# Reordering the ticks of a mixture-of-experts stage: hidden products at the end of a tick, outputs between the two turnings, and a shorter chain for the quantisation scales

### What does this kernel compute?

```python
def qgroup(w):
    shp = w.shape
    w2 = w.reshape(-1, GS)                       # GS = 128
    wmax = jnp.max(w2, -1, keepdims=True)
    wmin = jnp.min(w2, -1, keepdims=True)
    scales = jnp.clip(wmax - wmin, 1e-05, None) / QMAX       # QMAX = 15
    base = jnp.clip(jnp.round(-wmin / scales), 0.0, QMAX)
    wq = (jnp.clip(jnp.round(w2 / scales) + base, 0.0, QMAX) - base) * scales
    return wq.reshape(shp)
...
tv, ti = jax.lax.top_k(probs, TOPK)              # TOPK = 2
tv = tv / jnp.sum(tv, axis=-1, keepdims=True)
...
for e in range(E):                               # E = 8
    up = jax.nn.silu(hn @ qgroup(w1[e]).T) * (hn @ qgroup(w3[e]).T)
    moe = moe + rw[:, e:e + 1] * (up @ qgroup(w2[e]).T)
return h + moe.reshape(B, S, D)
```

### What was edited?

In each tick TensorE now does first turning, output product, second turning, turning of up, hidden product. A pass's hidden products begin in the tick four after its first tile, one earlier than before, and the sorted rows are turned one tick earlier. ScalarE begins a tick with silu of the pair whose hidden product ended the tick before, and copies up after the w2 part. VectorE gates after the maximum, adds the outputs in the same tick's second half, and takes the minimum in one operation. The scales of two tiles are made in six operations in place of seven: the clipping and the rounding of the base are folded into others.

```diff
-HIDDEN_AT, OUTPUT_AT = 5, 6
-GATE_AT = (6, 6, 6, 6, 6, 6, 6, 0)
-ROWS_AT, SHARES_AT = 5, 2
+HIDDEN_AT, OUTPUT_AT = 4, 6
+GATE_AT = (6, 6, 6, 6, 6, 6, 6, 6)
+ROWS_AT, SHARES_AT = 4, 2
...
-SCALE_PARTS = 7
+SCALE_PARTS = 6
...
                 elif part == 3:
-                    dve.scalar_tensor_tensor(base, lo, -1.0, inv, ALU.mult, ALU.mult).then_inc(scale_step, 1)
+                    dve.scalar_tensor_tensor(base, lo, 0.0, inv, ALU.min, ALU.mult).then_inc(scale_step, 1)
                 elif part == 4:
-                    dve.tensor_scalar(base, base, ROUND, ROUND, ALU.add, ALU.subtract).then_inc(scale_step, 1)
-                elif part == 5:
-                    dve.tensor_scalar(base, base, 0.0, 15.0, ALU.max, ALU.min).then_inc(scale_step, 1)
+                    dve.tensor_scalar(shift, base, -15.0, ROUND_UP, ALU.max, ALU.subtract).then_inc(scale_step, 1)
                 else:
-                    dve.tensor_scalar(shift, base, ROUND_UP, -1.0, ALU.add, ALU.mult).then_inc(scales_ready, 1)
+                    dve.tensor_scalar(base, shift, ROUND_UP, -1.0, ALU.add, ALU.mult).then_inc(scales_ready, 1)
...
             def first_half(tick):
-                pair = pair_at(OUTPUT_AT + 1, tick)
-                if pair is not None:
-                    add_pair(pair)
                 part_of_scales(tick, 0)
                 extreme(tick + STATS, HI, ALU.max)
                 part_of_scales(tick, 1)
+                pair = pair_at(HIDDEN_AT + 1, tick)
+                if pair is not None:
+                    gate(pair)
...
                 part_of_scales(tick, 3)
-                pair = pair_at(HIDDEN_AT, tick)
-                if pair is None:
-                    extreme(tick + STATS, LO, ALU.min)
-                else:
-                    at = GATE_AT[pair % PAIRS]
-                    if at > 0:
-                        extreme(tick + STATS, LO, ALU.min, slice(0, at))
-                    gate(pair)
-                    if at < BLK:
-                        extreme(tick + STATS, LO, ALU.min, slice(at, BLK))
+                pair = pair_at(OUTPUT_AT, tick)
+                if pair is not None:
+                    add_pair(pair)
+                extreme(tick + STATS, LO, ALU.min)
                 part_of_scales(tick, 4)
                 if live(tick + SCALE_LAG):
                     own_clip(tick + SCALE_LAG)
                 part_of_scales(tick, 5)
-                part_of_scales(tick, 6)
...
             for tick in range(1, TICKS[-1] + 1):
+                pair = pair_at(HIDDEN_AT + 1, tick)
+                if pair is not None:
+                    silu_pair(pair)
                 if live(tick + SCALE_LAG):
                     scale_blocks(tick + SCALE_LAG, range(0, 4))
                 if live(tick):
                     w13_unit(tick)
+                if live(tick + SCALE_LAG):
+                    scale_blocks(tick + SCALE_LAG, range(4, 8))
+                if live(tick):
+                    w2_unit(tick)
                 pair = pair_at(HIDDEN_AT + 1, tick)
                 if pair is not None:
                     up_pair(pair)
-                if live(tick + SCALE_LAG):
-                    scale_blocks(tick + SCALE_LAG, range(4, 8))
-                pair = pair_at(HIDDEN_AT, tick)
-                if pair is not None:
-                    silu_pair(pair)
-                if live(tick):
-                    w2_unit(tick)
...
                 if live(tick):
                     turn_unit(tick, 0)
+                pair = pair_at(OUTPUT_AT, tick)
+                if pair is not None:
+                    output(pair)
+                if live(tick):
+                    turn_unit(tick, 1)
                 pair = pair_at(HIDDEN_AT + 1, tick)
                 if pair is not None:
                     turn_up(pair)
                 pair = pair_at(HIDDEN_AT, tick)
                 if pair is not None:
                     hidden(pair)
-                if live(tick):
-                    turn_unit(tick, 1)
-                pair = pair_at(OUTPUT_AT, tick)
-                if pair is not None:
-                    output(pair)
```

### What does the profiler show before the change?

How to read it: one execution, slowest core, us unless ns; L and a number is a source line. 1 busy time by engine, 2 the same in 40 slices (tenths; PEclk the granted TensorE clock), 3 DMA queues, 4 the chain that set the end, 5 groups by cost and what they waited for, 6 DMA issues and landing times.

```text
span 1484.9 us, 26519 instructions
## 1 busy us (share of the span) xinstructions
PE 1320.3 (89%) x7536; PEld 936.7 (63%) x7536; DVE 1160.1 (78%) x2506; ACT 1045.8 (70%) x2621; POOL 864.6 (58%) x1747
## 2 busy tenths in 40 slices
PE   7898688799788878995799999999999999999993
PEld 3565355477445534854577777777777777777772
DVE  2686266788635547868999999999999999999833
ACT  1675365577345524736699999999999999999930
POOL 1355144366222302326778988778888888888852
PEclk9999899899899989996799999999999999999997
DMA  9020441443010000223534534333333333333114
GB/s 332 25 91 2 137 149 47 132 127 128 1 57 16 1 8 0 86 86 108 183 116 119 118 119 127 115 121 128 116 120 129 111 125 128 111 125 128 44 43 149
DMA packets 64982, 148.78 MB, mean 100 GB/s; under 512 B 11280, under 2 KB 34320, under 8 KB 64720
## 3 DMA queue, kind: packets, MB, share of 16 engines
q1 hardware_dynamic: 62752, 141.11, 29.3%
q0 software_dynamic: 2096, 6.04, 1.1%
HBM read 136.11 MB, written 11.02 MB: 99 GB/s over the span
## 4 chain that ended last, share of the span: by engine, by line
DVE 26%; PE 8%; ACT 8%; POOL 7%; issue 6%; DMA 0%; DVEq 0%; SPq 0%; POOLq 0%; ACTq 0%
DVE scales L1153 15%; POOL moe_tile L863 5%; ACT moe_tile L851 5%; PE moe_psH L1832 3%; DVE wT L857 2%; DVE oT_all L1588 2%; PE moe_psY L1851 2%; PE moe_psY L1866 1%; DVE moe_tile L857 1%; ACT moe_weights L1687 1%; POOL wT L863 1%; DVE moe_up L1577 1%; PE moe_psT L1819 1%; POOL sorted_in L1786 1%; ACT wT L851 1%
## 5 line engine op out<-in xcount | busy, mean ns | idle before, releaser
L863 POOL TENSOR_SCALAR moe_tile<-moe_tile,scales 128x128 f32<-128x128 f32 x672 | 304.8, 468 | 68.1 <-DVE moe_tile L857 67.9
L863 POOL TENSOR_SCALAR wT<-wT,scales 128x128 f32<-128x128 f32 x672 | 293.8, 451 | 57.6 <-DVE wT L857 57.2
L851 ACT ACTIVATE moe_tile<-moe_tile,scales 128x128 f32<-128x128 f32 x616 | 252.5, 493 | 24.8 <-DVE scales L1550 24.8
L851 ACT ACTIVATE wT<-wT,scales 128x128 f32<-128x128 f32 x616 | 252.1, 492 | 23.9 <-DVE scales L1550 23.9
L1832 PE MATMUL moe_psH<-moe_weights,wT 128*128 x840 | 216.8, 381 | 0.8 <-issue 0.8
L1832 PE MATMUL moe_psH<-moe_weights,moe_later 128*128 x840 | 215.6, 379 | 0.0
L1851 PE MATMUL moe_psY<-moe_weights,a 128*128 x420 | 201.5, 599 | 10.0 <-ACT a L1706 7.3
L1153 DVE TENSOR_REDUCE scales<-moe_tile 128x6 f32<-128x768 f32 (+1 forms) x164 | 202.4, 1234 | 0.2 <-issue 0.2
L1153 DVE TENSOR_REDUCE scales<-wT 128x12 f32<-128x1536 f32 (+1 forms) x149 | 200.2, 1344 | 0.0
L1832 PEld LDWEIGHTS moe_psH<-moe_weights,moe_later 128*128 128x128 f32 x840 | 159.7, 190 | 21.6
L1832 PEld LDWEIGHTS moe_psH<-moe_weights,wT 128*128 128x128 f32 x840 | 150.9, 190 | 17.7 <-issue 1.7
(11 more groups left out here) (405 smaller groups left out, 2764.6 us busy)
## 6 DMA issues: line engine op xcount, KB each, us to landing
wT<-w_moe_dram SPq DMA_DIRECT2D x56, 768.0 KB, 4.4
moe_tile<-w_moe_dram SPq DMA_DIRECT2D x56, 768.0 KB, 4.3
wT<-enc_dram SPq DMA_DIRECT2D x16, 512.0 KB, 7.3
mlp_raw<-w_mlp_dram SPq DMA_DIRECT2D x32, 256.0 KB, 3.5
blocks<-w_attn_dram SPq DMA_DIRECT2D x16, 320.0 KB, 2.9
sorted_in<-causal SPq DMA_DIRECT2D x1, 3840.0 KB, 21.9
wT<-key_mask_dram SPq DMA_DIRECT2D x1, 2048.0 KB, 13.2
w_v<-ca_wkv_dram SPq DMA_DIRECT2D x4, 512.0 KB, 3.6
```

Of the source, the lines that this page charges most:

```text
L851: ins = act.activation(out[:, b, :], w[:, b, :], ACT.Relu, bias=s[:, BASE, b:b + 1], scale=s[:, INV, b:b + 1])
L863: ins = pool.tensor_scalar(w[:, b, :], w[:, b, :], s[:, SHIFT, b:b + 1], s[:, SCALE, b:b + 1], ALU.add, ALU.mult)
```

### How long did it take before?

| | before |
|---|---|
| median of three runs | 1490.93 us |
| profiled execution, its own time | 1486.68 us |
| its span | 1484.9 us |
| busy in the whole span | PE 1320.3, DVE 1160.1, ACT 1045.8, POOL 864.6 us |
| busy share from 900 to 1400 us, mean | PE 98.7%, DVE 98.9%, ACT 94.4%, POOL 81.3% |
| granted clock of TensorE, 900 to 1400 us | 1.00 |
| starts of the first turning of ticks 2, 3, 4 | 704.21, 710.14, 716.03 us |
| idle TensorE before those | 11.18, 3.09, 3.06 us, ended by GpSimd's dequantisation |
| turning of the sorted rows, ahead of tick 5 | 719.32 to 732.13 us |
| last output product starts | 1461.79 us |

### Did it help?

Faster: a run takes 0.8% less time than it did.

The kernel after took 1478.17 us (median of five runs, 1475.52 to 1479.17) against 1490.72 us before, measured beside it (five runs, 1485.39 to 1492.51). The ratio is 0.992, with a 95% interval of 0.9902 to 0.9939. That is 12.5 us faster, inside the predicted range of 1466 to 1484; the forecast gain was 17.9 us.

The account below looks back on a forecast made before the run. VectorE and TensorE, both full in the expert stage, bound the kernel: 1.25 us less in each of 13.5 passes gives 17 us, the earlier beginning about 3 us, less a microsecond or so; predicted 1473 us, range 1466 to 1484.

Parts of the forecast that it names:

- VectorE as what bounds the pass: Expert stage: TensorE needs 51.0 us a pass, passes took 52.66 us; VectorE, 98.9 per cent busy, causes the 1.7 us loss.
- What one chained operation costs: VectorE's scales chain: one operation fewer in every second tick, counted at 0.2 us, 4 x 0.2 us in a pass.
- The minimum in one piece: VectorE's minimum whole instead of in two halves, seven ticks of eight: 0.06 us counted each, 7 x 0.06 a pass.
- The pass after: Eight ticks of the expert stage: 51.4 us, gaining 1.25 us in each of 13.5 passes, 17 us.
- some waiting stays: In each pass, VectorE needing 50.9 us and TensorE 51.0 still wait on each other; pass taken as 51.4 us.
- The earlier beginning: Hidden products one tick earlier: 3.46 us leaves the tail; with smoothing about 3 us gained, less about a microsecond if rows land late.
- The rival: ScalarE's silu heads its tick; missing the gate by 0.2 us in 112 ticks adds 22 us, about 1494 us; slower: 0.09.

### Why was the prediction right in direction and too large in size?

**The main cause.** The kernel before was held by VectorE, 98.9 per cent busy from 900 to 1400 us, and the change takes work from it. The clearest number is that of the shorter scales chain put alone into the kernel before: 10.2 us faster (1476.57 against 1486.75 us), with the pass of eight ticks down from 52.42 to 51.66 us. The new order with the long chain gave 5.1 us (1481.62 against 1486.75 us). Both together gave 12.5 us, less than the sum, but with intervals of about 3 us on each side the times alone do not show that. The passes do: 0.76 and 0.42 us apart, 0.64 together (51.78 us). Once the chain is short, the new order gains nothing more in a pass; it shortens the tail by 3.7 us (52.88 against 56.60 us) and gives 1.2 us back at the start (49.09 against 47.88 us).

**VectorE as what bounds the pass: right for the kernel before.** The claim was that TensorE needs 51.0 us in a pass and waits for VectorE for the rest. In the last pass, where VectorE has no tiles left to reduce, eight of TensorE's ticks took 50.96 us. The waits of the kernel before, 900 to 1316 us, about eight passes (total us, times, longest), show the way there:

```profile
ACT moe_tile L851 <- DVE scales L1550: 12.0, 16, 1.0
ACT wT L851 <- DVE scales L1550: 11.9, 16, 1.0
PE moe_psY L1851 <- ACT a L1706: 4.2, 11, 0.7
DVE moe_up L1577 <- ACT moe_silu L1700: 3.2, 8, 0.4
```

TensorE waited mostly for ScalarE's copy of `up`, and ScalarE for VectorE's scales; VectorE itself waited only 0.4 us in a pass (3.2 / 8). Whether the shorter chain helps by the time it frees or by handing the scales to ScalarE earlier was not separated.

**What one chained operation costs: right.** It was put at 0.2 us in every second tick, 0.8 us in a pass; put alone into the kernel before, the short chain shortened the pass by 0.76 us. The minimum in one piece was put at 0.4 us a pass; the new order without the short chain gave 0.42 us, but that run holds the rest of the order too, so this size is not shown.

**The pass after: the step that failed.** The forecast took 1.2 us of work off VectorE, said that with both engines near 51 us "some waiting stays", and took 0.4 us for it, with no row behind that figure: a pass of 51.4 us and a gain of 1.25 us in each of 13.5 passes, 17 us. The pass measured 51.78 us, so the waiting was 0.8 us. Two errors add up. The pass of before had been averaged over twelve passes, 52.66 us, with one early pass of 55.02 us in it; the ten regular ones took 52.42 us. And the sum compared the total work of two engines over a pass, while their ticks are of unequal length. In the new order VectorE adds an output in the same tick in which TensorE makes it, and in the ticks up to the short one it has to wait for it (0.38, 0.15 and 0.35 us in the three ticks of one pass that end with the short one, 6.3 us over eight passes, where the kernel before had no such wait), so it cannot work ahead; behind TensorE's short tick of 4.98 us it is too slow, and the gate comes late. With 0.67 us of rounding (one block in place of eleven, 0.21 against 0.88 us) taken away behind the short tick the pass fell from 51.78 to 51.29 us; the same work taken away in a full tick left it at 51.75 us. The gain was 0.64 us a pass over ten regular passes, 6.5 us, and 1.7 us in the two before: 8.2 us where 17 were forecast. The whole stretch from tick 2 gained 10.7 us in the profiled executions. That the time still fell inside the range is owed to the width of the range, whose upper end allowed a gain of only 7 us.

The Trainium skill, in "Perfetto Trace Analysis", section Optimization Strategies, says that when the matmul engine is idle because it waits for others, those that block the critical path are to be optimised. This case agrees, and adds that the place within the pass counts: the same 0.67 us was worth 0.49 us a pass or nothing.

**The earlier beginning: right, in part.** That the hidden products begin one tick earlier, and the half ticks stand apart, was to give about 3 us, less a microsecond at the start. The tail from tick 111 became 3.9 us shorter: the last output product starts 30.03 us after the last first turning (1423.02 to 1453.05), against 33.70 us before (1428.09 to 1461.79), which is close to the 3.46 us of the one hidden product that was to leave it. But the start, from tick 2 to tick 8, became 1.4 us longer. With hidden products, output products and sorted rows one tick later, the stretch from tick 2 to the end was 3.4 us longer. The half hidden product and the half output, now two ticks apart, smooth nothing: the loss stands in the two ticks behind the short one, and with the short chain in the old order, where the two are neighbours, the pass was 51.66 against 51.78 us.

**The rival: absent as priced.** Silu at the head of ScalarE's tick, waiting for the hidden product, was to cost 0.2 us in each of 112 ticks if missed. The full ticks away from the short one stayed at 6.70 us. ScalarE with 3.3 us less work in a pass left it at 51.77 us. But the margin is thin: with two gates placed ahead of the maximum VectorE waited 0.75 us a pass for silu, and the pass rose to 52.07 us.

**What stays open.** The first two passes (53.15 and 52.87 us after) are longer than the others in every kernel; that was not pursued. About 0.3 us a pass are still lost with the rounding taken away, in the tick behind the short one (6.94 us there, 6.59 in the last pass). Which part of the new order gave the 0.42 us a pass with the long chain was not separated.

### What carries over to other kernels?

When two engines are both near full, compare their work over the stretch between two synchronising points, not over the whole period: here a gap on TensorE behind a light tick was closed only by work removed from the other engine inside that stretch. When two parts of a change relieve the same engine, expect less from both than the sum of what each gives alone (0.64 us a pass here, not 1.18). Take the period of a loop from its regular passes, and look at the first ones apart.

### What did the runs show of the hardware?

In these traces an operation of VectorE that does not depend on the one ahead starts before that one ends: the clip of the kernel after began 0.08 us after the start of the 0.16 us chained operation (1152.03 to 1152.11). A dependent one, in the kernel without the clip, starts behind the end: 0.21 us after the start of a 0.17 us operation (1149.87 to 1150.08). With the clip between them the two dependent operations also start 0.21 us apart, so there the small independent operation was nearly free, and taking it away gained nothing. The Trainium skill, in "VectorE: DVE Perf Modes", section The DRAIN you can't avoid, gives the same time for eight copies with a semaphore after each and with one after the last only. What differs between the two pairs above is that the second operation of one needs the result of the first; no run here takes only the semaphore away.
